# Feed-forward base products in three passes of split operands, and a new order of GpSimd's and VectorE's work around them

## What was changed

The base product takes a high and a low part of `xnT` and of `kern`, both float32r: xh*kh, xh*kl, xl*kh, 12 matmuls where 4 float32 ones stood. ScalarE makes `xnTh` with a second copy out of the same bank, VectorE makes `xnTl` out of it. `kern` is split once, at the end of the attention block: ScalarE makes four high parts, VectorE four low ones. `ax` keeps its float32 operands. VectorE's order in a tile becomes: moments 1 of p+2, low part of p-1, update p, `xnTl` of p+1, moments 2 of p, apply 1 of p+2, apply 2 of p. On GpSimd a quarter of the low part of the query weights comes between a tile's two roots instead of behind both. Buffers are shared between stages to make room.

```diff
@@ -388,6 +385,8 @@
             ffn.keep_a(act, eff_ps[0], 2)
             ffn.keep_a(act, eff_ps[1], 3)
             out_evacuate(PAIRS - 1, s_ps[:, 0])
+            act.wait_ge(s["v1"], PAIRS)
+            ffn.kern_high(act)
 
         @block.gpsimd
         def _(pool):
...
@@ -557,6 +556,7 @@
                     dve.wait_ge(s["l0q"], PAIRS)
                     ffn.norm1.apply(dve, ffn.xn[:], x_all[:, 0], 0)
             gather(PAIRS - 1, 1)
+            ffn.kern_low(dve)
 
         @block.tensor
         def _(pe):
...
@@ -717,8 +717,10 @@
 
     LOADS = 3
 
-    def __init__(self, al):
+    def __init__(self, al, wvl):
         self.kern = al.sb("kern", [P, KT, D])
+        self.kernh, self.kernl = wvl[:, :, 0:D], wvl[:, :, D:]
+        self.kern_hi, self.kern_lo = al.sem("kern_hi"), al.sem("kern_lo")
         self.b_all = al.sb("b_all", [P, PAIRS, D])
         self.xn = al.sb("xn", [P, D])
         self.norm1 = RowNorm(al, "norm1")
...
@@ -784,6 +786,17 @@
     def load_kern(self, sp, a):
         sp.dma_start(self.kern[:], a["kernel"].rearrange("(k p) o -> p k o", p=P)).then_inc(self.kern_in, 16)
 
+    def kern_high(self, act):
+        act.wait_ge(self.kern_in, 16)
+        for k in range(KT):
+            act.activation(self.kernh[:, k], self.kern[:, k], ACT.Copy).then_inc(self.kern_hi, 1)
+
+    def kern_low(self, dve):
+        for k in range(KT):
+            dve.wait_ge(self.kern_hi, k + 1)
+            dve.tensor_tensor(self.kernl[:, k], self.kern[:, k], self.kernh[:, k].bitcast(F32), ALU.subtract)\
+               .then_inc(self.kern_lo, 1)
+
     def load_b(self, sp, a):
         sp.dma_start(self.b_all[RANK:INNER], a["B_shared"].rearrange("r (o n) -> r o n", o=1)
                      .broadcast_to([RANK + 1, PAIRS, D])).then_inc(self.b_in, 16)
...
@@ -811,7 +825,7 @@
         out_ps = al.ps("out_ps", [P, 2, D])
         t2_ps = ffn.eff_ps[0][:].rearrange("p (k n) -> p k n", k=KT)
         s = {n: al.sem(n) for n in (
-            "t1", "t1_ev", "ax", "ax_ev", "axT", "axT_ev", "base", "out",
+            "t1", "t1_ev", "t1_hi", "t1_lo", "ax", "ax_ev", "axT", "axT_ev", "base", "out",
             "x2", "t2", "hi", "lo", "ones")}
         block = ctx.enter_context(nc.Block())
 
...
@@ -831,9 +845,10 @@
                 norm2.root(pool, p)
 
             for p in range(KT + 1):
-                tile(p)
+                norm1.root(pool, p + 2)
                 if p:
                     att.wq_low(pool, 0, [p - 1])
+                norm2.root(pool, p)
             with pool.Fori(KT + 1, PAIRS - 2) as p:
                 tile(p)
             tile(PAIRS - 2, False)
...
@@ -846,6 +861,7 @@
                 act.wait_ge(s["t1"], p + 1)
                 after(act, s["base"], p)
                 act.activation(xnT[:], t1_ps[:], ACT.Copy).then_inc(s["t1_ev"], 1)
+                act.activation(xnTh[:], t1_ps[:], ACT.Copy).then_inc(s["t1_hi"], 1)
 
             def middle(p):
 
...
@@ -889,10 +905,10 @@
                 xp = tile_of(x_all, p)
                 dve.wait_ge(s["out"], p + 1)
                 dve.scalar_tensor_tensor(xp, tile_of(out_ps, p % 2), gates[:, 2:3], xp, ALU.mult, ALU.add).then_inc(s["x2"], 1)
-                dve.wait_ge(s["x2"], p + 1)
-                norm2.moments_of(dve, xp, p)
+
+            def apply2(p):
                 after(dve, s["t2"], p)
-                norm2.apply(dve, xn2[:], xp, p)
+                norm2.apply(dve, xn2[:], tile_of(x_all, p), p)
 
             def low(p):
                 dve.wait_ge(s["hi"], p + 1)
...
@@ -900,28 +916,39 @@
                 dve.tensor_tensor(xTl[:, :, cols], t2_ps, xTh[:, :, cols].bitcast(F32), ALU.subtract)\
                     .then_inc(s["lo"], 1)
 
-            def tile(p, more=True, before=True):
+            def turned_low(p):
+                dve.wait_ge(s["t1_hi"], p + 1)
+                after(dve, s["base"], p)
+                dve.tensor_tensor(xnTl[:], t1_ps[:], xnTh[:].bitcast(F32), ALU.subtract).then_inc(s["t1_lo"], 1)
+
+            def tile(p, more=True, before=True, turned=True):
                 if more:
                     norm1.moments_of(dve, tile_of(x_all, p + 2), p + 2)
                 if before:
                     low(p - 1)
+                update(p)
+                if turned:
+                    turned_low(p + 1)
+                dve.wait_ge(s["x2"], p + 1)
+                norm2.moments_of(dve, tile_of(x_all, p), p)
                 if more:
                     apply1(p + 2)
-                update(p)
-
+                apply2(p)
+
+            turned_low(0)
             apply1(1)
             tile(0, before=False)
             with dve.Fori(1, PAIRS - 2) as p:
                 tile(p)
             tile(PAIRS - 2, more=False)
-            tile(PAIRS - 1, more=False)
+            tile(PAIRS - 1, more=False, turned=False)
             low(PAIRS - 1)
 
         @block.tensor
         def _(pe):
             def transpose(p):
                 pe.wait_ge(norm1.applied, p + 1)
-                after(pe, s["t1_ev"], p)
+                after(pe, s["t1_lo"], p)
                 for k in range(KT):
                     last = pe.transpose(t1_ps[:, k], xn[:, k * P:k * P + P], ident[:])
                 last.then_inc(s["t1"], 1)
...
@@ -936,13 +963,18 @@
                 last.then_inc(s["ax"], 1)
                 if not isinstance(p, int) or p >= 2:
                     pe.wait_ge(s["x2"], p - 1)
+                pe.wait_ge(s["t1_hi"], p + 1)
+                out = tile_of(out_ps, p % 2)
+                for n, part in enumerate((kernh, kernl)):
+                    for k in range(KT):
+                        if k == KT - 1 and n == 1:
+                            pe.wait_ge(s["ax_ev"], p + 1)
+                            after(pe, s["axT_ev"], p)
+                        pe.matmul(out, xnTh[:, k], part[:, k], start=(k == 0 and n == 0), stop=False)
+                pe.transpose(axT_ps[:], ax[:], ident[:]).then_inc(s["axT"], 1)
+                pe.wait_ge(s["t1_lo"], p + 1)
                 for k in range(KT):
-                    if k == 2:
-                        pe.wait_ge(s["ax_ev"], p + 1)
-                        after(pe, s["axT_ev"], p)
-                    last = pe.matmul(tile_of(out_ps, p % 2), xnT[:, k], kern[:, k], start=(k == 0), stop=False)
-                    if k == 2:
-                        pe.transpose(axT_ps[:], ax[:], ident[:]).then_inc(s["axT"], 1)
+                    last = pe.matmul(out, xnTl[:, k], kernh[:, k], start=False, stop=False)
                 last.then_inc(s["base"], 1)
 
             def again(p):
...
@@ -961,7 +993,7 @@
             transpose(0)
             ffn.effective_b(pe, 1)
             pe.wait_ge(ffn.shared, KT)
-            pe.wait_ge(ffn.kern_in, 16)
+            pe.wait_ge(ffn.kern_lo, KT)
             base(0)
             transpose(1)
             pe.wait_ge(s["ones"], 1)
...
@@ -1168,11 +1200,11 @@
 class AttentionInputs:
 
 
-    def __init__(self, al, k_dram, v_dram, bank):
+    def __init__(self, al, k_dram, v_dram, bank, wvh):
         self.cosq, self.sinq = al.sb("cosq", [P, SEQ]), al.sb("sinq", [P, SEQ])
         self.cap = al.sb("cap", [P, PAIRS, 2, SEQ])
         self.wq_land = al.sb("wq_land", [P, KT, GH * DK])
-        self.wqh, self.wql = al.sb("wqh", [P, KT, GH * DK], F32R), al.sb("wql", [P, KT, GH * DK], F32R)
+        self.wqh, self.wql = wvh[:, :, 0:GH * DK], wvh[:, :, GH * DK:]
         self.wo_land = al.sb("wo_land", [P, GH, D])
         self.kT = al.sb("kT", [P, PAIRS * P])
         self.vr = al.sb("vr", [P, PAIRS, DK])
...
@@ -1231,7 +1263,7 @@
         al = Pool(nc, ctx, "g")
         cosq, sinq, cap, wqh, wql = att.cosq, att.sinq, att.cap, att.wqh, att.wql
         wo_land, kT, vr = att.wo_land, att.kT, att.vr
-        woh, wol = al.sb("woh", [P, GH, D], F32R), al.sb("wol", [P, GH, D], F32R)
+        woh, wol = ffn.kernh, ffn.kernl
         qT = ffn.lora[:].rearrange("p c (b h q) -> p (c b) h q", h=GH, q=SEQ)
         qcos, qsw = ffn.b_all[:, 4:6], ffn.b_all[:, 6:8]
         S = ffn.kern[:].rearrange("p k (u h n) -> p (k u) h n", u=2, h=2)
...
@@ -1766,12 +1798,13 @@
         x_all = al.sb("x_all", [P, PAIRS, D])
         small = al.sb("small", [P, SMALL_WIDTH])
         ident, gates = small[:, SMALL["ident"]], small[:, SMALL["gates"]]
-        ffn = FfnInputs(Pool(nc, ctx, "ffn"))
-        layer_0_attention(nc, a, x_all, small, k_dram, v_dram, ffn)
-        al = Pool(nc, ctx, "att")
         xTh = al.sb("xTh", [P, KT, PAIRS * P], F32R)
         xTl = al.sb("xTl", [P, KT, PAIRS * P], F32R)
-        att = AttentionInputs(al, k_dram, v_dram, ffn.eff_ps[1])
+        wvh = al.sb("wvh", [P, KT, GROUPS * DK], F32R)
+        wvl = al.sb("wvl", [P, KT, GROUPS * DK], F32R)
+        ffn = FfnInputs(Pool(nc, ctx, "ffn"), wvl)
+        layer_0_attention(nc, a, x_all, small, k_dram, v_dram, ffn, (xTh, xTl, wvh, wvl))
+        att = AttentionInputs(Pool(nc, ctx, "att"), k_dram, v_dram, ffn.eff_ps[1], wvh)
```

(6 more changed lines are left out.)

## The computation

```python
def _L0_ffn_ref(x, gate, kernel, bias, lora_A, lora_B, lora_A_shared, lora_B_shared):
    base_out = jnp.matmul(x, kernel) + bias
    b = gate.shape[0]
    x_flat = x.reshape(b, -1, x.shape[-1])
    A_eff = jnp.einsum('bn,nri->bri', gate, lora_A)
    B_eff = jnp.einsum('bn,nor->bor', gate, lora_B)
    Ax = jnp.einsum('bri,bti->btr', A_eff, x_flat)
    delta_flat = jnp.einsum('bor,btr->bto', B_eff, Ax)
    Ax_s = jnp.einsum('ri,bti->btr', lora_A_shared, x_flat)
    delta_flat = delta_flat + jnp.einsum('or,btr->bto', lora_B_shared, Ax_s)
    delta = delta_flat.reshape(x.shape[:-1] + (kernel.shape[-1],))
    return base_out + (SCALING * delta).astype(base_out.dtype)
...
x = x + jnp.tanh(g_ffn[0]) * _L0_ffn_ref(_layernorm(x, axis=-1), ...)
x = x + jnp.tanh(g_xattn[1]) * _L1_xattn_ref(_layernorm(x, axis=-1), ctx_4096, ctx_4096, ...)
```

## Where the time went without the edit

| What | us |
|---|---|
| Median of 3 runs (lowest, highest) | 799.06 (798.64, 802.09) |
| Profiled execution, its own time | 801.22 |
| Its span | 799.4 |
| PE busy / DVE busy / ACT busy / POOL busy, whole span | 747.1 / 564.7 / 355.4 / 325.3 |
| First transpose of the feed-forward stage starts at | 241.49 |
| Last eight float32 passes ahead of it (L759, `effective_b`) | from 237.57, 3.60 long |
| Starts of the last four tiles' `ax` products (L934) | 270.99, 277.70, 284.41, 290.82 |
| One ScalarE copy, 128x512 SBUF to float32r (L1220) | 0.621 mean |
| One VectorE low part, 128x512 from PSUM (L900) | 0.692 mean |
| VectorE's apply 2 (L142) of the tile without low parts of weights on GpSimd | 0.55 |

### Its profile

How to read it: one execution, slowest core, us unless ns; L and a number is a source line. 1 busy time by engine, 2 the same in 40 slices (tenths; PEclk the granted TensorE clock), 3 DMA queues, 4 the chain that set the end, 5 groups by cost and what they waited for, 6 DMA issues and landing times.

```text
span 799.4 us, 16272 instructions
## 1 busy us (share of the span) xinstructions
PE 747.1 (93%) x6156; PEld 570.5 (71%) x6156; DVE 564.7 (71%) x916; ACT 355.4 (44%) x652; POOL 325.3 (41%) x251
## 2 busy tenths in 40 slices
PE   5799999999999998789999999999999999999895
PEld 3687777777875556657777777777777877777683
DVE  4898798778854755774774865964955956947866
ACT  5566665666544223352343344433343433523322
POOL 2745754575461313551361443434424433423012
PEclk9899999999999999899999999999999999999999
DMA  8442102220147010120310310310301301200002
GB/s 305 137 133 80 56 23 79 79 65 23 44 134 187 0 54 21 46 66 22 107 53 1 105 52 0 105 52 0 124 33 32 126 0 30 75 0 27 1 1 107
DMA packets 35411, 51.65 MB, mean 65 GB/s; under 512 B 5675, under 2 KB 17963, under 8 KB 35379
## 3 DMA queue, kind: packets, MB, share of 16 engines
q1 hardware_dynamic: 35235, 50.93, 19.7%
q10 hardware_dynamic: 144, 0.29, 0.1%
HBM read 40.73 MB, written 10.49 MB: 64 GB/s over the span
## 4 chain that ended last, share of the span: by engine, by line
issue 25%; PE 15%; POOL 12%; DVE 7%; ACT 2%; POOLq 0%; DVEq 0%; ACTq 0%
POOL ffn_b_all L1412 6%; PE ffn_eff_ps L87 6%; PE att_a_ps L87 5%; POOL att_wql L1225 3%; POOL g_wol L1418 3%; DVE ffn_lora L1478 2%; ACT ffn_b_all L1305 2%; PE g_o_ps L1683 1%; DVE ffn_kern L1495 1%; DVE g_smax L1503 1%; DVE ffn_kern L1505 1%; PE g_m_ps L1159 1%; PE g_s_ps L1703 1%; DVE g_ssum L1509 0%; DVE all_x_all L1536 0%
## 5 line engine op out<-in xcount | busy, mean ns | idle before, releaser
L1412 POOL TENSOR_TENSOR ffn_b_all<-ffn_b_all,att_sinq 128x512 f32<-128x512 f32 x64 | 89.0, 1395 | 195.1 <-ACT ffn_b_all L1305 195.1
L1330 ACT ACTIVATE g_oh<-g_o_ps 128x512 fp32r<-128x512 f32 x56 | 30.4, 595 | 108.2 <-PE g_o_ps L1683 108.0
L1478 DVE TENSOR_TENSOR ffn_lora<-ffn_b_all 128x512 f32<-128x512 f32 x64 | 63.7, 997 | 19.6 <-POOL ffn_b_all L1412 19.6
L1418 POOL TENSOR_TENSOR g_wol<-att_wo_land,g_woh 128x512 fp32r<-128x512 f32 x28 | 39.4, 1437 | 64.8 <-ACT g_woh L1311 64.8
L432 POOL TENSOR_TENSOR ffn_b_all<-ffn_b_all,a_srec 128x1504 f32<-128x1504 f32 x16 | 43.5, 2719 | 51.5 <-DVE a_srec L494 51.5
L87 PE MATMUL ffn_eff_ps<-att_xTh,att_wql 128*128 128x512 f32 x128 | 53.2, 416 | 2.7 <-PEq L799 1.7
L1305 ACT ACTIVATE ffn_b_all<-att_a_ps 64x512 f32<-64x512 f32 x64 | 38.0, 594 | 39.0 <-DVE ffn_lora L1478 26.3
L1305 ACT ACTIVATE ffn_b_all<-ffn_eff_ps 64x512 f32<-64x512 f32 x64 | 38.0, 594 | 38.7 <-PE ffn_eff_ps L87 26.0
L1530 DVE TENSOR_TENSOR g_ol<-g_o_ps,g_oh 128x512 fp32r<-128x512 f32 x56 | 36.0, 684 | 24.6 <-ACT g_oh L1330 24.6
L87 PE MATMUL ffn_eff_ps<-g_woh,g_ol 128*128 128x512 f32 x112 | 44.9, 401 | 8.5 <-DVE ffn_b_all L1466 6.8
L1316 ACT ACTIVATE ffn_kern<-ffn_kern 128x512 f32<-128x512 f32 x32 | 20.3, 633 | 72.2 <-DVE ffn_kern L1505 71.9
(11 more groups left out here) (220 smaller groups left out, 1996.7 us busy)
## 6 DMA issues: line engine op xcount, KB each, us to landing
att_wq_land<-in_wq SPq DMA_DIRECT2D x8, 1024.0 KB, 6.0
att_wo_land<-in_wo SPq DMA_DIRECT2D x8, 1024.0 KB, 5.3
k_scratch<-ffn_kern SPq DMA_DIRECT2D x8, 512.0 KB, 2.6
v_scratch<-a_vrow SPq DMA_DIRECT2D x8, 512.0 KB, 3.2
att_kT<-k_scratch SPq DMA_DIRECT2D x8, 512.0 KB, 3.8
att_vr<-v_scratch SPq DMA_DIRECT2D x8, 512.0 KB, 3.3
a_ctx_t<-in_ctx SPq DMA_DIRECT2D x8, 256.0 KB, 3.3
a_land<-in_wk SPq DMA_DIRECT2D x8, 256.0 KB, 3.4
```

Source lines behind the costliest of these rows:

```text
L1330: act.activation(oh[:, :, :, b], o_ps[b][:], ACT.Copy).then_inc(s["ohi"], 2)
L1412: pool.tensor_tensor(t, t, sinq[:].rearrange("p (o q) -> p o q", o=1).broadcast_to([P, D // SEQ, SEQ]), ALU.mult).then_inc(s["qsin"], 1)
L1418: pool.tensor_tensor(low[:, h], wo_land[:, h], high[:, h].bitcast(F32), ALU.subtract)\
L1478: dve.tensor_tensor(qT[:, half * 8:half * 8 + 8, h, :], qcos[:, i % 2].rearrange(per_seq, q=SEQ), qsw[:, i % 2].rearrange(per_seq, q=SEQ), ...
```

## On the chip

New time over old: 0.9957, so close to no change.

The kernel after took 797.43 us (median; 795.13 to 800.11) where the kernel before, run beside it, took 800.17 us (median; 798.64 to 802.90). The ratio is 0.9957 with a 95% interval of 0.9946 to 0.9969: faster by about 3.4 us, 2.5 to 4.3. The two medians themselves lie only 2.74 us apart (0.9966, inside the interval), so the size of the gain is known no better than to about 1 us. The prediction of 797.3 us was made from a median of 799.06 us, so its forecast was a gain of 1.75 us; that the two absolute times lie so close (797.3 and 797.43) is luck, owed to the median of before, which came out 1.1 us higher in the longer series.

The account below looks back on a forecast made before the run. VectorE's chain, 6.2 us a tile, was to bound the loop in place of TensorE. Tiles 3 to 7 -2.2, tile 0 -0.65, tiles 1 and 2 +0.2, opening +0.9: -1.75 us, so 797.3 us, range 794.6 to 800.6.

Parts of the forecast that it names:

- TensorE's loop was nearly full, and split passes relieve it by 0.65 us a tile: Feed-forward loop, period 6.71 us: 12 split passes take about 2.8 us where 8 took 3.4, 5.2 us over 8 tiles.
- The collision of VectorE's second apply with GpSimd: Feed-forward loop: second apply takes 1.41 us beside GpSimd's low parts, 0.55 without; it cost the loop about 0.3 us.
- VectorE's chain as the new bound, 6.2 us: Feed-forward loop: update 0.75, `xnTl` 0.7, moments 1.1, root 0.74, apply 0.55, the rest 2.35, together 6.2 us.
- Tiles 1 and 2 gain nothing: Feed-forward tiles 1 and 2: one more ScalarE copy of 0.6 us delays turning `ax`; 0 and 0.2 us lost.
- The split of `kern` opens the stage 0.9 us late: End of attention stage: four ScalarE copies of 0.62 us, then VectorE's low parts, open the next stage about 0.9 us later.
- The sum: Whole kernel: -2.2 - 0.65 + 0.2 + 0.9 = -1.75 us, so 797.3 us, within 0.5%.

## Afterwards

### Why the prediction was right, and where it was off

**The main cause.** The feed-forward stage became 3.47 us shorter, from 61.30 to 57.83 us, and opened 1.10 us later (counted from a ScalarE copy that the change does not touch), 2.37 us net. It took both halves of the change, the split and the new orders. Three split passes in place of float32 relieve TensorE by about 0.65 us a tile, but the low part that they need lengthens VectorE's chain; with the split alone, both old orders kept, the stage took 61.65 us and the kernel 1.0007 of before. Moving GpSimd's low parts of weights away from VectorE's second apply shortens that apply from 1.41 to 0.55 us, but with float32 products TensorE bounds the loop at 6.50 us a tile, 0.21 less than before; with the new orders alone the stage took 60.45 us, the kernel 0.9995 of before. With the split in place VectorE's chain is the bound, and GpSimd's place is worth 3.48 us: put back alone, it made the stage 61.31 us again, 0.86 to 0.88 us longer in each of the four tiles concerned.

**TensorE's loop was nearly full, and split passes relieve it by 0.65 us a tile.** Held. Tile 0, in which TensorE waits for nothing with either kernel, gained 0.64 us.

**The collision of VectorE's second apply with GpSimd.** The prediction expected VectorE work which reads PSUM to be spared beside GpSimd's low part, and it is: low part, update and `xnTl`, each with one operand in PSUM, take 0.69, 0.75 and 0.68 us there. The Trainium skill, page "SBUF — State Buffer", section "SBUF: two separate sides", says that VectorE and GpSimd share one pair of ports under an exclusive lock, which goes to whichever instruction starts first, where VectorE's works in a mode that uses both ports or has two inputs in SBUF. The traces agree in that the later one is the one held up: the apply of 1.41 us started 0.14 us after GpSimd's operation of 1.27 us and ended 0.28 us after it. That the collision cost the old loop 0.3 us was a little high: the new orders alone gave 0.21 us a tile. The prediction had compared with the last tile's 6.41 us, in which the next `ax` product starts 1.00 us after the low-rank product, against 1.10 in the loop without the collision.

**VectorE's chain as the new bound, 6.2 us.** The chain is update, `xnTl`, moments, GpSimd's root, apply 2, then transposes, high part and low part up to the next update. Held: the period is 6.22 to 6.24 us. That it is this chain was shown by the longer apply, which went into the period whole. Its terms were off and cancel: from the end of the moments to apply 2 it takes 1.01 us, not 0.74, since the root now takes 0.82 us instead of 0.55 beside apply 1, while update and `xnTl` follow each other after 0.67 and 0.60 us, not 0.75 and 0.7, and the rest took 2.30 us, not 2.35. That the sum came out so well is in part luck.

**Tiles 1 and 2 gain nothing.** This step failed. It had ScalarE's queue, one copy longer, hold back the turning of `ax`, for 0 and 0.2 us lost. Tile 1 gained 0.11 and tile 2 0.38 us. The mechanism is there: in tile 1 of after TensorE waited 0.24 us for the copy of `ax` (the line below). Its size was off: each copy was put at its whole 0.6 us, while ScalarE's copies start 0.48 to 0.55 us apart (`xnT` at 255.73, `xnTh` at 256.21; four high parts of weights in 2.20 us), so in tile 2 the copy of `ax` was through at 259.00, just as TensorE came to need it.

```profile
253.21 0.51 PE L973 MATMUL f_out_ps<-all_wvl,f_xnTh 128*128 128x512 f32 x1 [0.24 <-ACT f_ax L870]
```

**The split of `kern` opens the stage 0.9 us late.** Right in kind, 1.10 us in size; the split moved earlier gave back all of it. Here too two errors nearly cancel. With four copies of 0.62 us in a row ScalarE's high parts were to end 2.5 us after its last other work, and VectorE's low parts 1.0 us behind them; the high parts ended 2.07 us after it (four in 2.17 us, overlapping) and the low parts 1.64 us behind them. These four, with two operands in SBUF, took 3.16 us, since the first, beside GpSimd's update of `x`, took 1.35 us and the others 0.68; once they no longer met the update they took 2.50 us. So 0.66 of the 1.10 us works out as a second collision.

**The sum.** The prediction had -2.65 us in the stage and +0.9 at its opening, -1.75; the traces have -3.47 and +1.10, -2.37. Of the 0.82 us missed in the stage, 0.69 are tiles 1 and 2. The times have -3.4 us by the ratio (-2.5 to -4.3) and -2.7 by the medians, and -2.4 by the medians when the kernel after was measured again. So the forecast, within 0.5% and a small gain, held, at half to three quarters of the size; that 797.3 us was met within 0.2 us is luck, as the kernel before had come out 1.1 us slower than the median that the forecast started from.

By the ratios, 1.1 us of the gain lies neither in the stage nor in its opening. The kernels with the split all came out 0.0004 to 0.0024 below what stage and opening give, two of the five by more than their intervals. By the medians the same five lie between 0.0017 below and 0.0010 above, so the excess itself is not well shown. One candidate is the clock at the start of the next stage: it was at 1.2 GHz in two of three traces of kernels without the split and in one of five with it, and the twelve products there take 1.4 us longer at it. Eight traces can't tell that from chance, and it stays open.

### What to carry to other kernels

When two engines each nearly bound a loop, price a relief of one only together with what it adds to the other: here the new orders alone were worth 0.85 us of stage, the split alone cost 1.44 us with its later opening, and both together gained 2.37. Before adding work to an engine, look in the timeline for its operations that take longer than their equals elsewhere (1.41 beside 0.55 us): what runs beside them may be moved to where the engine reads PSUM, and here that move was worth 3.48 us once the split was in. All engines wait at the boundary between two stages, so work placed in front of it delays the next stage as soon as it ends last (1.10 us here); in the trace with the same work in an earlier gap of the same engines, that delay was gone.

### What the runs showed of the hardware

When a GpSimd and a VectorE operation meet, either can be the one that waits. GpSimd's root on 128x1 values takes 0.55 us alone and 0.82 us when VectorE's apply 1 (0.55 us, SBUF to SBUF) started 0.13 us ahead of it; it then ended 0.40 us after the apply. It was not expected that an operation of one column would be held up by it.

The granted clock at one and the same place of the program differs from trace to trace: in three of eight traces the first products of the next stage ran at 1.2 GHz (0.43 us from start to start) and in five at 2.4 GHz (0.23 us), each time after four transposes and an idle stretch of 1.68 or 1.69 us. The kernel before and the kernel with nothing but other buffers, whose work is the same, fell on different sides; the two traces of the kernel after fell on the same. The Trainium skill says on its page "TensorE: Matmul & The Clock Gate", section "What's actually happening", that the number of products at the lower clock at the start of a kernel varies from run to run of the same kernel. These traces show a difference of this kind in the middle of one, between two kernels of the same work; between two executions of one kernel none was seen here.
